# Attention with values as the stationary operand in column tiles and row-sum scaling on GpSimd

### What does this kernel compute?

```python
# _L0_attn_ref
scores = jnp.einsum('bqhd,bkhd->bhqk', q, k) + bias
attn = jax.nn.softmax(scores, axis=-1)
out = jnp.einsum('bhqk,bkhd->bqhd', attn, v).reshape(b, s, H * DK)
return out @ Wo
...
# _L0_xattn_ref (project) and _L1_xattn_ref (plain: no q, k, v projections)
scores = jnp.where(mask == 0, -1e9, jnp.einsum('bhqd,bhkd->bhqk', Q, K) / math.sqrt(D_K))
x = jnp.einsum('bhqk,bhkd->bhqd', jax.nn.softmax(scores, axis=-1), V)
return x.transpose(0, 2, 1, 3).reshape(B, S, D) @ w_o.T
...
x = x + attention(layernorm(x), ...)
```

### What was edited?

The values become the stationary operand. A matmul takes one head's values (64 columns) in self-attention, or in cross attention a 32-column block that holds one head's 16 columns beside 16 zero columns, so that two heads accumulate into one block; the transposed probabilities (128 columns) are streamed. Consecutive matmuls go to different column tiles, 2 of 64 or 4 of 32. The output comes out already transposed, so the step OT is gone, and the new step O splits it directly from the PSUM tile of the outputs. The inverse row sums are applied before the transposes: GpSimd multiplies the probabilities, 4 heads at a time (step N). T runs two groups behind E and V three groups behind; `prob`, `nmax` and `rinv` have 4 buffers in place of 2, `probT` 4 in place of 2. In "plain" GpSimd also copies the loaded values into the blocks with zeros (VC), and the load of the next values moves from g = 1 to g = 0.

```diff
+    TILE = 64 if own else 32
+    PER = TILE // HD
+    order = list(range(GH)) if own else [h for e in range(PER) for h in range(e, GH, PER)]
...
         for g in range(4):
+            ago = [(u, g - k) if g >= k else (o, g - k + 4) for k in range(4)]
+            live = [prev or g >= k for k in range(4)]
             steps.append(("E", u, g, 0))
-            if live2:
-                steps.append(("VA", *before2))
-            if live:
-                steps.append(("T", *before, 0))
+            if live[1]:
+                steps.append(("N", *ago[1]))
+            if live[2]:
+                steps.append(("T", *ago[2], 0))
+            if live[3]:
+                steps.append(("V", *ago[3]))
...
-            if ended:
-                steps.append(("OT", b, 0))
+            if live[3] and (own or ago[3][1] % 2):
+                steps.append(("O", *ago[3]))
             steps.append(("E", u, g, 1))
-            if live:
-                steps.append(("T", *before, 1))
+            if live[2]:
+                steps.append(("T", *ago[2], 1))
...
# GpSimd
+                    elif k == "VC":
+                        u = s[1]
+                        pool.wait_ge(s_c[u], 16 * wk.half("VC", 1 - u))
+                        hold(s_pv, wk.count("V", -2))
+                        nc.gpsimd.tensor_copy(places(vv[u]), cs[u][:, :, :].rearrange("p b (a e d) -> p (b a) e d", e=PER, d=HD)).then_inc(s_vc, 1)
+                    elif k == "N":
+                        g = s[2]
+                        wait(pool, s_rinv, wk.count("N"))
+                        for half in range(2):
+                            hs = half_heads(half)
+                            nc.gpsimd.tensor_tensor(prob[g][:, hs, :], prob[g][:, hs, :], rinv[g][:, hs].unsqueeze(2).to_broadcast([P, 4, P]),
+                                                    ALU.mult).then_inc(s_norm, 1)
...
# TensorE
                     elif k == "T":
-                        wait(pe, s_exp, wk.count("T", 1, 4))
+                        wait(pe, s_norm, wk.count("T", 1))
...
-                            mm = nc.tensor.matmul(o_ps[:, 64 * h:64 * h + 64],
-                                                  probT[h // 4][:, h % 4, :], vv[u][:, g // 2, col:col + 64],
-                                                  start=True, stop=True)
+                        wait(pe, s_ptc, wk.count("V", 1, 2))
+                        if own or g % 2 == 0:
+                            wait(pe, s_osplit, wk.count("O"))
+                        for i, h in enumerate(order):
+                            pt = probT[g % 2][i // 4][:, i % 4, :]
+                            if own:
+                                at, col = TILE * (h % 2), P * (h // 2)
+                                head = HD * (GH * (g % 2) + h)
+                                v = vv[u][:, g // 2, head:head + HD]
+                            else:
+                                at, col = TILE * (h // PER), P * (g % 2)
+                                pair = (HEADS * (g // 2) + GH * (g % 2) + h) // PER
+                                v = vv[u][:, pair, PER * (h % PER):PER * (h % PER) + PER, :].rearrange("p x d -> p (x d)")
+                            mm = nc.tensor.matmul(o_ps[at:at + TILE, col:col + P], v, pt, start=(h % PER == 0), stop=(h % PER == PER - 1))
...
-                    elif k == "OT":
-                        m = begin(wk)
-                        for c in range(4 if own else 2):
-                            cc = 4 * half + c
-                            mm = nc.tensor.transpose(m_ps[m][:, P * c:P * c + P], flat[:, P * cc:P * cc + P], ident)
...
# ScalarE
+                    elif k == "O":
+                        c0, n = o_chunks(s)
+                        wait(act, s_pv, wk.count("V"))
+                        nc.scalar.activation(flat_part(oT, 0, c0, n), o_ps[:, 0:P * n], ACT.Copy).then_inc(s_ohigh, 1)
...
# VectorE
+                    elif k == "N":
+                        g = s[2]
+                        wait(dve, s_exp, wk.count("N", 1, GH))
+                        nc.vector.reciprocal(rinv[g][:, :], rsum[g][:, :]).then_inc(s_rinv, 1)
...
+                    elif k == "O":
+                        c0, n = o_chunks(s)
+                        dve.wait_ge(s_ohigh, wk.count("O", 1))
+                        nc.vector.tensor_tensor(flat_part(oT, 1, c0, n), o_ps[:, 0:P * n],
+                                                oT[0][:, c0:c0 + n, :].rearrange("p c t -> p (c t)"), ALU.subtract).then_inc(s_osplit, 1)
...
-                        nc.vector.tensor_tensor(dst, src, inv, ALU.mult).then_inc(s_on, 1)
```

More of the change, by code:

```diff
@@ L196, in attention_phase @@
     OC = HEADS * HD // P
+    TILE = 64 if own else 32
+    PER = TILE // HD
     scale = 1.0 if own else (0.25 if kind == "project" else 1.0 / 16.0)
-    stretch = kind == "plain"
-    npt, nmisc = (2, 1) if stretch else (1, 2)
+    order = list(range(GH)) if own else [h for e in range(PER) for h in range(e, GH, PER)]
+    npt, nmisc = (2, 1) if kind == "plain" else (1, 2)
     def unit(u, prev, nxt):
@@ L219, in unit @@
         else:
-            f = [[[], [], []], [[], [], []], [[("LNT", o)], [], [("CT", o)]], [[], [], []]]
+            f = [[[("VC", u)], [], []], [[], [], []], [[("LNT", o)], [], [("CT", o)]], [[], [], []]]
         if not nxt:
-            f = [[[s for s in part if s[:2] == ("VP", u)] for part in slot] for slot in f]
+            f = [[[s for s in part if s[0] in ("VP", "VC") and s[1] == u] for part in slot] for slot in f]
         for g in range(4):
-            before, before2 = ((u, g - 1) if g else (o, 3)), ((u, g - 2) if g > 1 else (o, 2 + g))
-            live, live2 = prev or g > 0, prev or g > 1
+            ago = [(u, g - k) if g >= k else (o, g - k + 4) for k in range(4)]
+            live = [prev or g >= k for k in range(4)]
             steps.append(("E", u, g, 0))
-            if live2:
-                steps.append(("VA", *before2))
-            if live2 and stretch:
-                steps.append(("V", *before2))
-            if live:
-                steps.append(("T", *before, 0))
-            if live2 and not stretch:
-                steps.append(("V", *before2))
+            if live[1]:
[4 more added lines that the diff above has]
+                steps.append(("V", *ago[3]))
             if g == 0 and nxt:
                 steps.append(("LN1", o))
-                if kind == "project":
+                if not own:
                     steps.append(("LDC", o))
-            b = before2[1] // 2
-            ended = live2 and before2[1] % 2 == 1
             steps += f[g][0]
-            if ended:
-                steps.append(("OT", b, 0))
+            if live[3] and (own or ago[3][1] % 2):
+                steps.append(("O", *ago[3]))
             steps.append(("E", u, g, 1))
-            if live:
-                steps.append(("T", *before, 1))
-            if ended and own:
-                steps.append(("OT", b, 1))
+            if live[2]:
+                steps.append(("T", *ago[2], 1))
             steps += f[g][1]
@@ L255, in unit, with drain @@
                 steps += [("UNIT", o), ("S", o, 0)]
-            if g == 1 and nxt and kind == "plain":
-                steps.append(("LDC", o))
             steps += f[g][2]
-            if ended:
-                steps.append(("WO", b, nxt or g < 2))
-        return steps
+            if live[3] and ago[3][1] % 2:
+                steps.append(("WO", ago[3][1] // 2, True))
+        return steps
+    def drain(u):
+        steps = [("N", u, 3), ("T", u, 2, 0), ("V", u, 1), ("O", u, 1), ("T", u, 2, 1), ("WO", 0, False),
+                 ("T", u, 3, 0), ("V", u, 2)]
+        if own:
+            steps.append(("O", u, 2))
+        return steps + [("T", u, 3, 1), ("V", u, 3), ("O", u, 3), ("WO", 1, False)]
     pre = {"self": [("LN1", 0), ("LN2", 0), ("LNT", 0)] + [("QK", 0, c) for c in range(8)],
@@ L269, in attention_phase @@
         pre.append(("VP", 0, 0))
-    post = [("VA", 1, 2), ("T", 1, 3, 0), ("V", 1, 2), ("T", 1, 3, 1), ("VA", 1, 3), ("V", 1, 3)]
-    post += [("OT", 1, 0)] + ([("OT", 1, 1)] if own else []) + [("WO", 1, False)]
-    MISC = ("LNT", "CT", "QK", "QP", "KP", "VP", "OT", "WO")
+    post = drain(1)
+    MISC = ("LNT", "CT", "QK", "QP", "KP", "VP", "WO")
     def splits(k):
-        return k == "OT" or k == "LNT" and kind != "plain" or k == "CT" and kind == "project"
+        return k == "LNT" and kind != "plain" or k == "CT" and kind == "project"
     def kinds(s):
@@ L325, in attention_phase @@
             cs = [sb(f"cs{u}", [P, 2, D]) for u in range(2)]
-            vv = [sb(f"v{u}", [P, 2, D]) for u in range(2)] if kind == "project" else cs
+            vv = [sb(f"v{u}", [P, 2 * HEADS // PER, PER * PER, HD]) for u in range(2)]
             maskraw = sb("maskraw", [P, 2, P], I32)
@@ L330, in attention_phase @@
             cT = [sb(f"cT_{part}", [P, DC, 2 * P]) for part in ("high", "low")]
-        prob = [sb(f"prob{g}", [P, GH, P]) for g in range(2)]
```

(74 more changed lines are left out.)

44 lines of the change are left out of this document (13 added, 31 removed).

### Where does the old version spend its time?

How to read it: one execution, slowest core, us unless ns; L and a number is a source line. 1 busy time by engine, 2 the same in 40 slices (tenths; PEclk the granted TensorE clock), 3 DMA queues, 4 the chain that set the end, 5 groups by cost and what they waited for, 6 DMA issues and landing times. The chain is left out here.

```text
span 5733.7 us, 112795 instructions
## 1 busy us (share of the span) xinstructions
PE 4849.5 (85%) x35621; PEld 4281.9 (75%) x35621; DVE 3638.6 (63%) x13088; ACT 2277.7 (40%) x8231; POOL 818.3 (14%) x971
## 2 busy tenths in 40 slices
PE   5999999999799997507997777688885999999998
PEld 5988889888688886405886544577774888887887
DVE  4555555554577775387675566566664887787777
ACT  2555554555577775100221111577774111111111
POOL 1000000000111111102553222111113000000000
PEclk9999999999899998556998777899997999999999
DMA  2000000000111111201332110111112000000000
GB/s 65 20 20 18 16 20 18 20 17 13 53 49 48 48 48 59 88 0 48 90 83 39 36 37 33 48 52 52 51 49 74 12 16 16 12 12 16 16 12 8
DMA packets 149032, 205.51 MB, mean 36 GB/s; under 512 B 18144, under 2 KB 122864, under 8 KB 148720
## 3 DMA queue, kind: packets, MB, share of 16 engines
q1 hardware_dynamic: 110416, 110.41, 6.3%
q0 software_dynamic: 38400, 92.31, 5.7%
HBM read 143.95 MB, written 58.72 MB: 35 GB/s over the span
## 5 line engine op out<-in xcount | busy, mean ns | idle before, releaser
L599 ACT ACTIVATE xattn_prob<-xattn_prob,xattn_nmax 128x128 f32<-128x128 f32 x2048 | 792.6, 392 | 79.7 <-DVE xattn_nmax L655 79.4
L655 DVE CUSTOM_DVE_ANT_0 xattn_prob<-xattn_s,xattn_maskadd 128x128 f32<-128x128 f32 x2048 | 452.3, 286 | 135.7 <-PE xattn_s L489 135.7
L1967 ACT ACTIVATE moe_sg<-moe_g 128x512 f32<-128x512 f32 x272 | 162.4, 597 | 921.7 <-PE moe_g L1924 921.0
L599 ACT ACTIVATE attn_prob<-attn_prob,attn_nmax 128x128 f32<-128x128 f32 x1024 | 396.6, 391 | 128.3 <-DVE attn_nmax L655 128.3
L2064 DVE SCALAR_TENSOR_TENSOR moe_acc<-moe_d,moe_comb,moe_acc 128x256 f32<-128x256 f32 x960 | 396.7, 475 | 9.2 <-PE moe_d L1935 9.2
L599 ACT ACTIVATION_READ_ACCUMULATOR xattn_prob<-xattn_prob,xattn_nmax 128x1 f32 x2048 | 391.8, 191 | 0.0
L1935 PE MATMUL moe_d<-wdown_high,moe_hT 128*128 128x256 f32 x1088 | 311.8, 287 | 66.3 <-DVE moe_acc L2064 66.3
L605 ACT ACTIVATE xattn_probT<-xattn_t 128x512 f32<-128x512 f32 x512 | 300.6, 587 | 155.2 <-PE xattn_t L497 152.7
L497 PE MATMUL xattn_t<-ident,xattn_prob 128*128 128x128 f32 x2048 | 326.4, 288 | 2.8 <-ACT xattn_probT L605 1.7
L542 PE MATMUL attn_m<-attn_xnT_high,wqkv_high 128*128 128x256 f32 x1024 | 308.0, 301 | 12.4 <-DVE attn_oT_low L687 10.4
L489 PE MATMUL xattn_s<-xattn_kT,xattn_qT 64*128 64x128 f32 x4096 | 310.4, 293 | 1.7 <-DVE xattn_kT L702 0.9
(11 more groups left out here) (333 smaller groups left out, 13837.4 us busy)
## 6 DMA issues: line engine op xcount, KB each, us to landing
xattn_cs<-ctx SPq DMA_DIRECT2D x64, 256.0 KB, 2.8
x_after_xattn<-xattn_xout POOLq DMA_DIRECT2D x128, 128.0 KB, 2.0
expert_w_full<-L_ffn_W SPq DMA_DIRECT2D x16, 1024.0 KB, 6.3
attn_xs<-x SPq DMA_DIRECT2D x32, 256.0 KB, 2.7
attn_xres<-x POOLq DMA_DIRECT2D x64, 128.0 KB, 2.3
x_after_attn<-attn_xout POOLq DMA_DIRECT2D x64, 128.0 KB, 2.0
xattn_xs<-x_after_attn SPq DMA_DIRECT2D x32, 256.0 KB, 3.4
xattn_xres<-x_after_attn POOLq DMA_DIRECT2D x64, 128.0 KB, 3.1
```

The costliest lines, as they stand in the source:

```text
L599: nc.scalar.activation(prob[g % 2][:, h, :], prob[g % 2][:, h, :], ACT.Exp, scale=-1.0, bias=nmax[g % 2][:, h:h + 1], accum_out=rsum[g][:, ...
L655: nc.vector.tensor_tensor_reduce(out=prob[g % 2][:, h, :], in0=s_ps[g % 2][j][:, P * kk:P * kk + P], in1=add, scale=-scale, scalar=BIG, op ...
L1967: nc.scalar.activation(sg[j][:, :], gps[j][:, :], ACT.Silu).then_inc(s_sg, 1)
```

### How long did it take before?

| what | value |
|---|---|
| time, median of 3 runs | 5743.24 us (5737.63 to 5749.27) |
| profiled execution, span | 5733.7 us |
| TensorE matmul busy | 4849.5 us, 85% of the span |
| VectorE busy | 3638.6 us, 63% |
| ScalarE busy | 2277.7 us, 40% |
| GpSimd busy | 818.3 us, 14% |
| exponentials of one head, self-attention | 1024, 391 ns each |
| exponentials of one head, both cross attentions | 2048, 392 ns each |
| exponentials of one head from 3800 to 4200 us | 548, so 68.5 groups, 5.8 us each |

### Did it help?

Run time went down by 4.9%.

The changed kernel takes 5460.45 us (median, 5454.43 to 5463.92) against 5740.43 us before (5737.22 to 5749.27); the ratio is 0.9511, 95% interval [0.9499, 0.9522]. The forecast was 5,455 us. The sum behind it was 288 us against 280 measured: 158 us in self-attention and 130 us in the two cross attentions. Measured were 137.6 and 142.5 us, so its parts were less good than its sum.

A forecast was written before the change was run, and what follows sets the result against it. The prediction took TensorE to bound all three attention stages. Savings of 143 us in self-attention, 130 us kept in cross attention and 15 us for waits sum to 288 us, giving 5,455 us, range 5,350 to 5,610.

The forecast's parts named there:

- The sum behind it: Whole kernel: 143 us in self-attention, 130 us in cross attention and 15 us for waits, 288 us saved.
- 158 us in self-attention: Self-attention: 143 us of removed TensorE time plus an estimated 15 us for waits around the output transposes.
- The main cause: All three attention stages: TensorE sets the pace, so removing its work saves 143 us in self-attention, 171 us in cross attention.
- the pace of the scores: New value matmuls: 16 take 1.16 us instead of 1.68, saving 67 us in self-attention and 133 us in cross attention.
- The share that cross attention keeps: Cross attention: three quarters of 171 us kept, 130 us, because ScalarE, engine waits and a sagging clock give some back.
- ScalarE, at nearly 88%: Cross attention: ScalarE's busy share would rise to nearly 88% while waits between engines begin to bind.
- GpSimd fits: Cross attention: two multiplications of 1.26 us take 2.5 of a group's 5.8 us; transposes a group later cover the latency.
- the fear that they double: Cross attention: GpSimd's multiplications take 5 us a group beside VectorE's traffic and set the pace, about 5,815 us; slower 0.07.
- The output transposes: Removed from TensorE at 0.59 us for four: 76 us saved in self-attention, 38 us in cross attention.
- The 15 us added for waits around them: Self-attention: an estimated extra saving of 15 us for waits around the removed output transposes.
- column tiles that do not overlap: Value matmuls: without overlap only the output transposes' share of the saving stays, about 5,630 us; no separate chance given.
- The sag of the clock: Cross attention: the granted clock should drop as TensorE idles, as at 87% busy with clock 0.93; no separate size given.

### Why was the prediction right, and which of its terms were not?

**The main cause held.** The kernel got faster, 5740.43 to 5460.45 us, because TensorE has less to do in stages that TensorE paced. In self-attention this accounts for nearly the whole gain of 137.6 us. A group's 16 value matmuls went from 1.68 to 1.02 us, start to start, which is 84 us over 128 groups. With as many transposes put back on TensorE as the change had removed, and read by nobody, the stage grew by 51.6 us. Together that is 136 us. Of the 84 us, 59.4 us came back when the value matmuls were issued tile by tile, so that neighbours cannot overlap and the run takes 1.51 us; the other 0.17 us a group is read from the trace alone.

In cross attention, with the value matmuls done three times over, the first stage grew by 32.5 of its 93.2 us. TensorE then had 47 us less to do than before, was busy 99% of the middle of the stage, and the stage was 61 us shorter than before. The second grew by 57.4 us, more than its 49.3 us gain, although TensorE still had less to do than before: there the rest of the change costs time. What the longer lags between the steps and VectorE's missing output scaling gave by themselves, no run shows.

**The value matmuls were mis-sized, a little in self-attention and badly in cross attention.** The prediction took the pace of the scores, 1.16 us for 16 matmuls that alternate between two row tiles. That figure is their busy time; from start to start, as the 1.68 us was read, they take 1.09 us. With two column tiles the value matmuls measured 1.02 us, with four 0.57 us. So TensorE was spared 84 us in self-attention and not 67. In cross attention it was spared (1.68 - 0.57) x 128 + (1.83 - 0.57) x 128 = about 303 us, not 133. The Trainium skill's page "TensorEngine Tiling (Array Packing)", section Key Properties, says that different tiles can load weights and multiply in parallel; in self-attention the trace agrees, 1.02 us alternating against 1.51 us tile by tile. Whether the 0.57 us comes from four tiles or from weights of 32 columns, no run here separates; leaving each tile only after two heads made it 0.60 us.

**The share that cross attention keeps was wrong the other way.** The prediction kept three quarters of 171 us, 130 us. The two stages gained 142.5 us, but out of more than 300 us of spared TensorE time, so less than half. Two errors met here, and self-attention's forecast of 158 us was 20 us too high. That the sum of 288 us came within 8 us of the 280 measured is partly luck: the errors cancelled.

**What takes the rest was named wrongly.** The prediction named ScalarE, at nearly 88%. It is busy 87% and 81%, but with its row sums left out, 43 us less work in a window of 350, the stages lost only 12.0 and 3.1 us. A busy share of 87% was not the limit. In the second stage 47 us of it was a wait in GpSimd's order of work.

**GpSimd fits, but not where it stands.** The prediction compared lengths (2.5 us of 5.8 us) and concluded that the lag of one more group covers the latency. The multiplications are even shorter, 1.05 us, and the fear that they double, which would have given 5,815 us, was unfounded. What it overlooked is the order: GpSimd's step ahead of the scaling is to wait for a finished block, store it and issue the next load, and the scaling starts only behind that. In one case the inverse row sums were ready at 3705.89 us, the multiplication began at 3707.65 us, and TensorE had stood 2.59 us. With the store, and the load and bias addition that go with it, moved behind the scaling, the second cross attention fell from 679.6 to 632.2 us and the kernel to 5404.39 us. With the order left and the scaling cut to one column instead, the stage took 632.9 us, and TensorE still waited 30 us in 350 for GpSimd; so either edit alone removes about 47 us, and what both would give was not run. In the first cross attention the order is worth 4.5 us and cutting the scaling 24.9 us. The other 20 us can be the length of the multiplications or the hold-up of a VectorE instruction beside them, shown below; no run tells these apart. What holds the first cross attention at 711 us after that, with TensorE and ScalarE both under 90%, stays open.

**Smaller terms.** The output transposes were priced at 0.59 us for four in self-attention, from a run that stood ahead of the scores; another in the same stretch took 0.44 us. Put back, four cost 0.40 us, so 51.6 us in place of 76 us. The 15 us added for waits around them have almost nothing left in the account above. The prediction's 5,630 us for column tiles that do not overlap also took the value matmuls to be no shorter then: issued tile by tile in self-attention they still took 1.51 us instead of 1.68, the cross attentions did not change, and the kernel took 5519.25 us. The sag of the clock was small: 0.92 to 0.89 in the second cross attention, 1.00 to 0.99 in the first.

### What carries over to other kernels?

When work moves to a little-used engine, read its order of instructions and not only its busy time. A wait that cost nothing on an idle engine (252 of 350 us before, 143 after) becomes the latency of everything that now stands behind it. Moving that wait was worth 47 us of 680, as much as leaving out the work itself.

A small operand that is made stationary, with neighbouring matmuls in different column tiles, shortened a run of 16 float32 matmul instructions from 1.68 us to 1.02 us with two tiles and to 0.57 us with four.

Self-attention, where TensorE was busy 97% before and 96% after, returned its removed TensorE time one for one. The first cross attention, also at 97% before, returned 93 of some 160 us, as TensorE fell to 87% there and other waits took over. So look at the busy share that will be left, not only at the one that there is. Once every engine is under 90%, ask with a run which of them still sets the time: cutting 15% off ScalarE's work gave almost nothing.

### What was not expected of the hardware?

A VectorE instruction of two elements a partition was held up by GpSimd's work. The addition that finishes the variances, 128x2, by tile (shortest/median/longest in ns), second cross attention: of the kernel before, of the changed kernel, and then with the scaling cut to one column:

```profile
L668 DVE TENSOR_SCALAR xattn_var<-xattn_mv x32: 169/542/875, 3617.6 to 4331.2; 128x2 f32<-128x2 f32 x32
```
```profile
L654 DVE TENSOR_SCALAR xattn_var<-xattn_mv x32: 169/1129/3798, 3387.6 to 4056.1; 128x2 f32<-128x2 f32 x32
```
```profile
L654 DVE TENSOR_SCALAR xattn_var<-xattn_mv x32: 169/169/170, 3363.4 to 3986.0; 128x2 f32<-128x2 f32 x32
```

The longest one stood from 4031.99 to 4035.79 us, while GpSimd multiplied and added without a pause of more than 0.1 us:

```profile
4031.03 2.05 POOL L439 TENSOR_TENSOR xattn_prob<-xattn_prob,xattn_rinv 128x512 f32<-128x512 f32 x2
4033.04 0.72 POOL L444 TENSOR_TENSOR xattn_xres<-xattn_xres,pw_bout 128x256 f32<-128x256 f32 x1
4033.72 2.03 POOL L439 TENSOR_TENSOR xattn_prob<-xattn_prob,xattn_rinv 128x512 f32<-128x512 f32 x2
4035.86 0.72 POOL L427 TENSOR_TENSOR xattn_rstd<-xattn_var,xattn_power 128x2 f32<-128x2 f32 x1
```

In the other direction and for the other VectorE instructions little showed: the mask-and-maximum instruction kept its 284 to 287 ns. The Trainium skill's page "GPSIMD Engine Reference", section 1. Specifications, says that the SBUF interfaces are shared with VectorE, with contention for VectorE instructions in a 2-port mode or with two SBUF inputs. The hold-up agrees with sharing; this addition has one SBUF input, and no trace here shows its mode.

Four transposes show 0.60 us of busy time and cost 0.40 us of the stage; three runs of the column-tiled matmuls back to back show 1.52 us of busy time where one alone shows 0.64 us. Here the busy times of pipelined matmuls overstate what their removal gives.

What follows a run changes its price. Four transposes of probabilities in self-attention take 0.44 us, start to start, with the value matmuls of the kernel before behind them, and 0.53 us with the column-tiled ones (medians); with transposes in between they are back at 0.43 us. Three column-tiled runs in a row take 1.45 us and one takes 0.57, so each added run costs 0.44 us.
